# Filler products in the waits of TensorE between attentions, and a reciprocal root of six dependent steps

**Trace summary.** One profiled execution on the slowest core, in us unless ns is written; L12 is line 12 of the kernel. 1 busy time (PEld: TensorE's weight loads), 2 busy tenths in 40 slices (PEclk: granted clock), 3 DMA queues, 4 the chain that ended last, 5 costly groups with the idle time before them and its releaser, 6 DMA issues. The chain is left out here.

```text
span 792.8 us, 14266 instructions
## 1 busy us (share of the span) xinstructions
PE 627.3 (79%) x4872; PEld 379.8 (48%) x4872; DVE 422.4 (53%) x921; ACT 464.4 (59%) x558; POOL 72.2 (9%) x148
## 2 busy tenths in 40 slices
PE   2687687887888764794489999999998699856898
PEld 1343344434444432572334545454554477644786
DVE  6555632232231335765488787878784326445543
ACT  3796969999999933570136666666666136303010
POOL 3010200001001030000011111111110200000000
PEclk9998989999999986797569999999999799979799
DMA  4886854384343132000702222222220640000000
GB/s 129 221 231 205 251 167 128 109 254 143 100 140 93 40 94 52 0 2 2 275 24 76 76 71 74 71 76 71 74 73 4 216 142 2 1 0 1 0 1 14
DMA packets 52695, 73.41 MB, mean 93 GB/s; under 512 B 10866, under 2 KB 29618, under 8 KB 52658
## 3 DMA queue, kind: packets, MB, share of 16 engines
q1 hardware_dynamic: 51890, 72.19, 31.2%
q10 hardware_dynamic: 768, 0.73, 0.3%
HBM read 58.89 MB, written 12.85 MB: 90 GB/s over the span
## 5 line engine op out<-in xcount | busy, mean ns | idle before, releaser
L1527 DVE TENSOR_REDUCE sb_m_blk<-ps 128x1 f32<-128x512 f32 x256 | 164.8, 686 | 40.4 <-PE ps L1401 40.2
L1355 ACT ACTIVATE sb_probs<-ps 128x1024 f32<-128x1024 f32 x128 | 125.7, 1030 | 61.3 <-PE ps L1431 61.2
L644 ACT ACTIVATE sb_probs<-ps 128x1024 f32<-128x1024 f32 x128 | 124.0, 1016 | 23.0 <-PE ps L690 20.5
L648 ACT ACTIVATE sb_probs<-sb_probs,sb_neg_cap,sb_cap 128x4096 f32<-128x4096 f32 x32 | 121.6, 3801 | 1.1
L707 PE MATMUL ps<-sb_probs,sb_v_st 128*32 128x256 f32 x1024 | 78.0, 403 | 38.3 <-ACT sb_probs L648 38.3
L1401 PE MATMUL ps<-sb_k_st,sb_q_m 96*128 96x512 bf16 x256 | 94.4, 401 | 8.9 <-DVE sb_m_blk L1527 3.3
L1431 PE MATMUL ps<-sb_q_st,sb_k_st 115*128 115x256 bf16 x512 | 78.1, 276 | 5.2 <-ACT sb_probs L1355 5.2
L690 PE MATMUL ps<-sb_q_st,sb_k_st 112*128 112x256 bf16 x512 | 76.2, 284 | 5.3 <-DMA sb_k_st<-k_parts_l 4.2
L690 PEld LDWEIGHTS ps<-sb_q_st,sb_k_st 112*128 112x128 bf16 x512 | 46.3, 101 | 49.2 <-ACT sb_probs L644 23.4
L1447 PE MATMUL ps<-sb_probs,sb_v_st 128*32 128x256 f32 x1024 | 69.1, 385 | 0.0
L1431 PEld LDWEIGHTS ps<-sb_q_st,sb_k_st 115*128 115x128 bf16 x512 | 48.2, 98 | 30.1 <-ACT sb_probs L1355 9.2
(11 more groups left out here) (254 smaller groups left out, 817.6 us busy)
## 6 DMA issues: line engine op xcount, KB each, us to landing
sb_k_st<-k_parts_l SPq DMA_DIRECT2D x223, 64.0 KB, 2.0
sb_k_st<-k_parts_l SPq DMA_DIRECT2D x93, 128.0 KB, 3.1
k_parts_l<-sb_v_proj SPq DMA_DIRECT2D x24, 256.0 KB
k_parts_l<-sb_early SPq DMA_DIRECT2D x48, 128.0 KB
sb_v_proj<-ctxT_blocks SPq DMA_DIRECT2D x8, 512.0 KB, 8.8
sb_early<-ctxT SPq DMA_DIRECT2D x8, 512.0 KB, 4.3
sb_v_rows<-ctx_by_pair SPq DMA_DIRECT2D x7, 512.0 KB, 4.8
sb_k_st<-k_parts_l SPq DMA_DIRECT2D x64, 32.0 KB, 1.7
```

Of the source, the lines that this page charges most:

```text
L644: a.activation(probs[:, j % 2, 4 * g:4 * g + 4, :], scores_bank(g), ACT.Tanh).then_inc(s["tanh"], 1)
L648: a.activation(probs[:, j % 2], probs[:, j % 2], ACT.Exp, bias=k.neg_cap[:, 0:1], scale=k.cap[:, 0:1]).then_inc(s["exp"], 1)
L1355: sc.activation(probs[:, g], scores_bank(g), ACT.Exp).then_inc(s["exp"], 1)
L1527: v.tensor_reduce(k.m_blk[:, b, q, blk:blk + 1], k.ps[:, 6 + idx % 2, :], AX.X, ALU.max).then_inc(s["m_read"], 1)
```

**Starting point.**

| what | value |
|---|---|
| median of three runs | 793.84 us |
| profiled execution, its own time | 794.62 us |
| span of the profile | 792.8 us |
| TensorE busy | 627.3 us (79%) |
| ScalarE busy | 464.4 us (59%) |
| VectorE busy | 422.4 us (53%) |
| mean granted TensorE clock | 0.922 |

**Computes.**

```python
x = x + _L0_xattn_ref(_layernorm(x), ctx, ctx, mask0, W_out, scale, log_C)   # 16 heads, tanh-capped logits
x = x + _L0_attn_ref(_layernorm(x), w_qkv, b_qkv, qn_w, kn_w, w_proj, b_proj)  # 16 heads of 16, q and k RMS-normed
x = x + _L0_ffn_ref(_layernorm(x), weight)      # rows rounded to 8 bits, ternary weights
x = x + _L1_xattn_ref(_layernorm(x), ctx, ctx, mask1, Wq, bq, Wk, bk, Wv, bv, Wo, bo)
x = x + _L1_attn_ref(_layernorm(x), Wq, bq, Wk, bk, Wv, bv, proj)            # 16 heads of 64, causal
x = x + _L1_ffn_ref(_layernorm(x), g1, g2, ...)   # 4-head latent attention, then 8 experts (top 2) and a shared one

def _layernorm(x, axis=-1, eps=1e-05):
    m = jnp.mean(x, axis=axis, keepdims=True)
    v = jnp.var(x, axis=axis, keepdims=True)
    return (x - m) / jnp.sqrt(v + eps)
```

**Modification.** Two things change. A function `keep_busy` issues float32 products of 128x128 by 512 columns into a bank of the accumulator memory that nobody reads; it is called at eight places (50 products in an execution, since the one in `update_pe` runs twice) just ahead of a wait. And `rsqrt` keeps its integer first step, but in place of three Newton steps it evaluates one polynomial of t = v*y*y, factored in two quadratics, in five further dependent steps.

```diff
 def rsqrt(k, link, n):
 
-    v, y, t = k.rs_v[:, 0:n], k.rs_y[:, 0:n], k.rs_t[:, 0:n]
+    v, y, t, z, w = (buf[:, 0:n] for buf in (k.rs_v, k.rs_y, k.rs_t, k.rs_z, k.rs_w))
     vec = k.nc.vector
+    (a1, b1), (a2, b2) = RSQRT_POLY[1:]
     link(vec.tensor_scalar(y.bitcast(I32), v.bitcast(I32), -0.5, RSQRT_MAGIC, ALU.mult, ALU.add))
-    for _ in range(3):
-        link(vec.tensor_tensor(t, y, y, ALU.mult))
-        link(vec.scalar_tensor_tensor(out=t, in0=t, scalar=-0.5, in1=v, op0=ALU.mult, op1=ALU.mult))
-        link(vec.scalar_tensor_tensor(out=y, in0=t, scalar=1.5, in1=y, op0=ALU.add, op1=ALU.mult))
+    link(vec.tensor_tensor(t, y, y, ALU.mult), vec.tensor_scalar(z, y, RSQRT_POLY[0], None, ALU.mult))
+    link(vec.tensor_tensor(t, t, v, ALU.mult))
+    link(vec.scalar_tensor_tensor(out=w, in0=t, scalar=a1, in1=t, op0=ALU.add, op1=ALU.mult),
+         vec.scalar_tensor_tensor(out=y, in0=t, scalar=a2, in1=t, op0=ALU.add, op1=ALU.mult))
+    link(vec.scalar_tensor_tensor(out=z, in0=w, scalar=b1, in1=z, op0=ALU.add, op1=ALU.mult))
+    link(vec.scalar_tensor_tensor(out=y, in0=y, scalar=b2, in1=z, op0=ALU.add, op1=ALU.mult))
...
+def keep_busy(k, n, bank):
+
+    for _ in range(n):
+        k.nc.tensor.matmul(k.ps[:, bank, :], k.ones_sq[:, :], k.w1_o[:, :, :].rearrange("p t n -> p (t n)"), start=True, stop=True)
+
+
 def update_pe(k, pe, tag, src, n_k, w, turn, norm=True):
...
     rows_linear(k, src, n_k, w, None, 1, k.sem(tag + "_y"))
     if norm:
+        keep_busy(k, 5, 6)
         pe.wait_ge(k.sem(tag + "_xn"), QT)
...
             t.matmul(k.ps[:, 7, 0:1], k.ones_sq[:, :], k.w_sum[:, :], start=True, stop=True).then_inc(k.sem("c_w_total"), 1)
+            keep_busy(k, 8, 6)
             pe.wait_ge(k.sem("b_qkn"), QT)
...
             last.then_inc(k.sem("b_qkT"), 1)
+            keep_busy(k, 4, 6)
             pe.wait_ge(k.sem("b_kT"), 1)
...
             update_pe(k, pe, "b", k.oT_pad, 4, k.w_proj0, False, norm=False)
 
+            keep_busy(k, 8, 6)
             pe.wait_ge(k.sem("c_aq"), 1)
...
+            keep_busy(k, 4, 6)
             masked = pe.value_load(k.masked_i[0:1, 0:1], min_val=0, max_val=1)
...
             small_pe(k, pe, causal)
+            keep_busy(k, 2, 0)
             pe.wait_ge(k.sem("e_oT"), 1)
...
+            keep_busy(k, 9, 0)
             pe.wait_ge(k.sem("f_xn"), QT)
...
+            keep_busy(k, 5, 0)
             pe.wait_ge(k.sem("g_xn"), QT)
```

More of the change, by code:

```diff
@@ L55 @@
 RSQRT_MAGIC = float(0x5F3759DF)
+RSQRT_POLY = (0.27406409802012394, (-0.9034915739820695, 1.7067952240054962), (-4.242021545393216, 5.265408709688565))
 class Kern:
@@ L111, in allocate @@
     k.rs_t = k.sb("rs_t", [P, 64])
+    k.rs_z = k.sb("rs_z", [P, 64])
+    k.rs_w = k.sb("rs_w", [P, 64])
     k.xn = k.sb("xn", [P, QT, D])
```

**Outcome.** The kernel now needs 2.3% less time.

The changed kernel takes 775.49 us (median of four runs, 774.97 to 778.20) against 793.78 us before. The ratio is 0.9771, with a 95% interval of 0.9753 to 0.9788: 18.3 us less. Run a second time, with other runs of the kernel before beside it, the same kernel gave 0.9800 (0.9773 to 0.9826), 15.9 us less.

The account below looks back on a forecast made before the run. Outside the cross attentions the kernel was taken as one chain of small steps where TensorE waits for VectorE. Root 5.2 plus clock 18 minus filler delay 2.9 gave 20.3 us less: 773.5 us, range 766.5 to 781.0.

Parts of the forecast that it names:

- The root: In each norm, ten dependent VectorE steps (1.97 us) become six, about 1.3 us: 0.65 us less per call.
- Eight calls: Eight uses of the shorter root on the path, one on 64 columns, at 0.65 us each: 5.2 us less.
- The root's saving: Shorter VectorE waits at the norms, entered in the sum as 5.2 us less, beside 18 us from the clock.
- The clock's gain: Outside the cross attentions, TensorE work the chain holds at level 0.5 takes half the time: 18 us less in all.
- first norm 4.5: After the norm ahead of the first self attention, four 512-column products and the value projection: 4.5 us less by the clock.
- second 2.3: After the norm ahead of the second self attention, TensorE's work takes 2.3 us less by the clock.
- third 2.6: After the norm ahead of the latent attention, TensorE's work takes 2.6 us less by the clock.
- fourth 3: After the norm ahead of the experts, TensorE's work takes 3 us less by the clock.
- the first feed forward's 0.3: In the feed forward of the first self attention, TensorE's work takes 0.3 us less by the clock.
- The delay by fillers: Fillers ending behind their waits add 2.9 us: 0.5 in all from lateness, 1.2 from slow ones after each cross attention.
- The feared case: Clock falls despite fillers: 50 at 1.72 us take 86 us against some 53 of waits, about 822 us; slower given 0.04.

**Why the prediction was right.**

The prediction was 773.5 us, within 766.5 to 781.0; the kernel took 775.5 us, and its direction, mechanism and size hold. Not every step did. In what follows the first norm is the one ahead of the first self attention, the second ahead of the second self attention, the third ahead of the latent attention and the fourth ahead of the experts; xn is the normalised copy of x for which TensorE waits.

The main cause: the filler products keep TensorE busy while VectorE works out each norm, so TensorE's granted clock stays at 1.0 (2.4 GHz) where it was 0.5 (1.2 GHz), and the products behind the waits take about half the time: the first norm's four products of 512 columns went from 6.60 us to 3.70. In the trace this is 14.5 of the 19.1 us between the two profiles, and the seven roots on the path are the other 4.6. It is shown by three runs. With the shorter root and no fillers the kernel took 791.5 us against 792.3, ratio 0.9989 (0.9968 to 1.0010). With half of the fillers at each place it took 783.9 us, ratio 0.9890, with idle time and slow products back. With the old root and fillers longer by one product at six of the nine waits it took 781.7 us, against 794.0, ratio 0.9849 (0.9824 to 0.9873), so about 12 of the 16 to 18 us come without any shorter root.

Point by point:

- The root was said to take 0.65 us less, by counting dependent steps. It takes 0.64 less (1.97 to 1.33 us). Eight calls were counted as 5.2 us; one of them pays nothing. Ahead of the second cross attention TensorE restarts behind a branch, 7.36 us after VectorE's start of that stage before and 7.23 us in the changed kernel, though xn was ready at about 5 and 4.4 us. Seven calls gave 4.6.
- The root's saving was taken as its own term, due whatever the fillers do. That does not hold. With the shorter root and no fillers the kernel gained 0.8 us (2.5 at most). In its profile TensorE began 1.25 us sooner at the third norm and the projections there took 0.77 us more: the clock came back 14.4 us after TensorE had run out of work, against 14.2 before, so more of the work ran at level 0.5. The same was seen at the second and fourth norm, and the opposite at the first, where the products took 1.1 us less; so this is one way in which the saving was lost, and the medians' small gain is not traced to it in full. With the fillers in place the new root and the old one differ by 3.6 us (781.7 with the old root and longer fillers, 778.2 with the new root, same chip). Not all of it is the root's: in the profile with the longer fillers those of the second norm ended 1.4 us late.
- The clock's gain was put at 18 us and measured 14.5. It was too large almost everywhere: first norm 4.5 against 3.4, second 2.3 against 2.0, third 2.6 against 2.0, fourth 3 against 2.0; only the first feed forward's 0.3 was too small, against 0.8. The terms took more products to be at level 0.5 than were, and took all falls to go. One stays ahead of the experts: a granted clock of 0.59 from 720 to 724 us, behind a wait of 1.0 us that has no filler. With one more product there the 16 instructions of the first expert took 3.72 us instead of 5.13, but they took 3.72 us as well in the kernel with the old root and longer fillers, with the same wait left open. At the second cross attention 3.6 us of idle time behind the four fillers and a wait of 4.1 us are open too: granted clock 0.58 from 376 to 380 us.
- The delay by fillers was put at 2.9 us (0.5, and 1.2 behind each cross attention) and is not seen in this profile: the five at the first norm lasted 4.58 us, those at the second 4.3, and both ended within about 0.1 us of xn. TensorE did arrive at level 0.5 at the first norm (0.50 from 286.5 to 293.8 us) but had its clock back as the fillers began, 0.98 over their stretch. That was luck in part. In a second profile of the same kernel the five at the first norm took 5.11 us and ended 0.3 us behind xn, and with the old root and six fillers those of the second norm took 6.60 us and ended 1.4 us behind it.
- The terms that missed stood on opposite sides: 3.5 us too much gain from the clock, 0.6 from the roots, 2.9 too much cost. They cancel in large part, and so it is in part luck that the sum, 20.3 us, came near the 19.1 us between the profiles and the 18.3 between the medians.
- The feared case, all 50 products at level 0.5 and a time of about 822 us, did not come about: TensorE's clock rows show 1.00 under nearly all fillers.

The Trainium skill, TensorE: Matmul & The Clock Gate, section "HAM oscillation — how this bites in real kernels", tells of a kernel in which each wait for data lets the clock fall, and the cost is paid anew at every wait. This kernel's trace before agrees: clock 0.50 behind the waits of 7.4, 7.7 and 8.9 us. The same page, section "What's actually happening", says that one and the same kernel has a different number of slow products from run to run. The runs here agree: the eight output projection instructions at the start of the first self attention took 3.78 us in the profile of the changed kernel and 1.99 us in that of the kernel with five fillers more, though the two are the same up to there.

**What to carry to other kernels.**

Where TensorE waits on a chain of short steps of another engine, look at its granted clock behind the wait before working on the chain: here seven roots shortened by 0.64 us each gave 0.8 us while the clock was low, and 56 filler products of 0.86 us, fitted to the waits of the old root, gave about 12. Fit the fillers to the wait as it will be once all else is done: at the third norm 1.1 us left open was followed by projections of 4.34 us instead of 2.69. A filler that starts while the clock is still low lasts longer and can end behind the wait, by 1.4 us at worst here. When two changes meet in one wait, price them together: the shorter root alone gave 0.8 us and the 50 fillers alone about 8, and both gave 15.9 to 18.3.

**What the runs showed of the hardware that was not expected.**

- A fall of the clock can come late. In the changed kernel TensorE was idle from 371.1 to 374.7 us at a granted clock of 1.00, and the clock was low only from 376 to 380 us, with TensorE at work.
- The clock's return did not keep a fixed distance from the restart of work: at the third norm it came 5.35 us behind it in the kernel before (707.75 to 713.1) and 6.85 us in the one with the shorter root alone, which began sooner (703.25 to 710.1).
- The same idle time was followed by a fall in one profile and not in another. Idle times of 1.1 and 1.0 us close together were followed by a granted clock of 0.52 over 3 us. One of 1.0 us ahead of the experts was followed by a fall in the changed kernel and by none with the old root and longer fillers. At the first norm 2.2 us of idle time were followed by products of 5.40 us with the old root and longer fillers, and 2.4 us by the same products in 3.70 us with the new root and five fillers more.
- At the first norm a VectorE instruction on 128x2 values ended within 0.04 us of the end of a 6.92 us MEMSET of GpSimd in all eight profiles, whenever it had started: it lasted 0.43 to 2.68 us there (1.01 in the kernel before, 0.43 in the changed one) and 0.17 us at the second norm, where no MEMSET runs beside it. Where it lasted 2.68 us, the output projection had ended 1.7 us sooner and xn came no sooner for it. No run moved the MEMSET, so that it is what VectorE waits for is read from the times alone.
- A branch can hide a filler: four fillers of 3.7 us put ahead of one changed its exit by 0.13 us (7.36 to 7.23 us from VectorE's start). What the branch waits for was not tried.
